# Idle TensorE products in the setup, and a later request of one x tile

**Trace summary.** The page is one execution under the profiler, slowest core; times in us unless marked ns, Lnnn a source line. Parts: engine busy times, 40 slices in busy tenths (PEclk is TensorE's granted clock), DMA queues, the critical chain, the costliest instruction groups (busy, mean ns, idle before and its releaser), DMA issues.

```text
span 409.2 us, 6631 instructions
## 1 busy us (share of the span) xinstructions
PE 388.9 (95%) x2178; PEld 256.6 (63%) x2178; DVE 310.4 (76%) x580; ACT 237.7 (58%) x328; POOL 127.3 (31%) x163
## 2 busy tenths in 40 slices
PE   2599999999999999999999999998999999999994
PEld 1478778878887887888788878873323333233331
DVE  6898769797877977877878876452777777877876
ACT  5965653755656647537556543533576666666562
POOL 6301001032112012011101201231567667666665
PEclk9989999999999999999999999999999999999999
DMA  5588969879889789899897897936489999999984
GB/s 113 165 255 272 299 205 319 269 194 345 231 238 327 218 253 307 227 287 270 235 321 236 224 339 214 291 70 167 129 291 263 274 292 271 267 288 285 276 285 175
DMA packets 94288, 102.13 MB, mean 250 GB/s; under 512 B 9142, under 2 KB 78014, under 8 KB 94254
## 3 DMA queue, kind: packets, MB, share of 16 engines
q1 hardware_dynamic: 61694, 85.55, 70.2%
q10 hardware_dynamic: 32560, 16.16, 14.4%
HBM read 67.77 MB, written 33.85 MB: 248 GB/s over the span
## 4 chain that ended last, share of the span: by engine, by line
PE 85%; ACT 4%; ACTq 3%; DMA 3%; DVE 2%; issue 2%; DVEq 0%
PE ps_y L933 34%; PE ps_y L1010 15%; PE ps_t L1018 14%; PE ps_y L930 7%; PE ps_y L939 7%; PE ps_t L875 6%; DMA xin<-in_x 2%; ACTq L493 1%; ACTq L235 1%; PE ps_k L882 1%; ACT L503 1%; DMA xc<-xin 1%; ACT L515 1%; DVE z L856 1%; ACT mag L515 1%
## 5 line engine op out<-in xcount | busy, mean ns | idle before, releaser
L933 PE MATMUL ps_y<-wh,xh 128*128 128x384 f32 (+2 forms) x320 | 110.1, 344 | 0.0
L605 ACT ACTIVATE wf<-ps_y,cols 128x512 f32<-128x512 f32 x128 | 77.6, 688 | 54.1 <-PE ps_y L1010 54.0
L933 PE MATMUL ps_y<-wl,xh 128*128 128x384 f32 (+2 forms) x320 | 104.8, 327 | 0.0
L933 PE MATMUL ps_y<-wh,xl 128*128 128x384 f32 (+2 forms) x320 | 104.4, 326 | 0.0
L482 POOL TENSOR_TENSOR z<-z,xc 128x512 f32<-128x512 f32 x63 | 80.0, 1270 | 45.0 <-DVE z L856 44.9
L520 ACT COPY xf<-ps_t 128x1024 f32<-128x1024 f32 x28 | 28.5, 1017 | 96.4 <-PE ps_t L875 96.4
L457 POOL TENSOR_TENSOR wb<-ws,cols 64x128 f32<-64x128 f32 x64 | 30.9, 482 | 154.8 <-DVE xin L785 104.7
L856 DVE SCALAR_TENSOR_TENSOR z<-ps_t,b_col,tmask 128x512 f32<-128x512 f32 x64 | 47.7, 747 | 31.7 <-PE ps_t L1018 31.7
L781 DVE TENSOR_TENSOR wl<-wf,wh 128x896 fp32r<-128x896 f32 x62 | 68.8, 1116 | 1.9 <-ACT wh L551 1.5
L742 DVE TENSOR_TENSOR xl<-xf,xh 128x1024 fp32r<-128x1024 f32 x30 | 37.0, 1234 | 38.4 <-ACT xh L529 38.0
L1010 PE MATMUL ps_y<-xc,wb 64*128 64x512 f32 x256 | 63.9, 615 | 1.7 <-DMA xc<-xin 1.0
(11 more groups left out here) (147 smaller groups left out, 319.2 us busy)
## 6 DMA issues: line engine op xcount, KB each, us to landing
wf<-kr SPq DMA_DIRECT2D x31, 1024.0 KB, 8.4
xcd<-xin SPq DMA_DIRECT2D x126, 128.0 KB, 5.9
out<-z SPq DMA_DIRECT2D x31, 512.0 KB, 5.3
xc<-xcd SPq DMA_DIRECT2D x30, 512.0 KB, 4.3
xin<-in_x ACTq DMA_DIRECT2D x116, 128.0 KB, 5.8
xin<-in_x SPq DMA_DIRECT2D x12, 128.0 KB, 3.1
wf<-kr SPq DMA_DIRECT2D x4, 256.0 KB, 4.4
ws<-in_L_cond_W_sess SPq DMA_DIRECT2D x2, 256.0 KB, 4.2
```

Of the source, the lines that this page charges most:

```text
L605: nc.scalar.activation(hid[:, k % 4, b, :], ps_h[:, k % 2, b, :], ACT.Gelu, bias=cols[:, k // 2, b:b + 1]).then_inc(hid_done, 1)
L933: last = nc.tensor.matmul(dst, v[:, xs, h, cols], lags(w, (2 * k + h) % 4, c, duos), start=(c == 0 and t == 0), stop=False)
```

**Old kernel.**

- time, median of 3 runs: 410.45 us (410.17 to 410.87)
- the profiled execution's own time: 410.99 us
- its span in the profile: 409.2 us
- TensorE busy: 388.9 us, 95% of the span
- VectorE, ScalarE, GpSimd busy: 76%, 58%, 31%
- eight transpositions of x of pair 3 (L875): from 19.30, over 1.35 us
- the two products of L908, 256 columns each: from 20.45, over 1.06 us
- transfers of x requested by SyncE between 8 and 26 us: 3.1 us from issue to landing (median)
- the four `wf` transfers of L342: 4.4 us from issue to landing (median)

**Task.**

```python
# x: (B=64, C=64, T=1024) f32
def _L0_cond_ref(u, log_dt, C, log_A_real, A_imag, D, length):
    dt = jnp.exp(log_dt)
    Cc = C[..., 0] + 1j * C[..., 1]
    A = -jnp.exp(log_A_real) + 1j * A_imag
    dtA = A * dt[:, None]
    Ct = Cc * (jnp.exp(dtA) - 1.0) / A
    K = 2.0 * jnp.einsum('hn,hnl->hl', Ct, jnp.exp(dtA[:, :, None] * jnp.arange(L))).real
    y = irfft(rfft(u, n=2 * L) * rfft(K, n=2 * L)[None], n=2 * L)[..., :L]   # causal convolution
    y = y + u * D[:, None]
    return y * (jnp.arange(L)[None, :] < length[:, None])[:, None, :]

def _L1_cond_ref(x, session_ids, channel_counts, seq_lens, W_sess, b_sess, W2, b2):
    xm = x * cmask[:, :, None]
    h = gelu(jnp.einsum('bct,bch->bht', xm, W_sess[session_ids]) + b_sess[session_ids][:, :, None])
    out = jnp.einsum('bht,hs->bst', h, W2) + b2[None, :, None]
    return out * tmask[:, None, :]

x = x + _L0_cond_ref(x, ...)
x = x + _L1_cond_ref(x, ...)
```

**Modification.** The requests of x of the fourth pair (`load_first_x(3)`) move behind the store of the first kernel rows. On TensorE eight products of the identity with itself, into an unused part of `ps_k`, are put between the transpositions of the first three pairs and `kernels(1)`; behind the transposition of the fourth pair, four such products of 128 columns take the place of one with 256 columns of `xf`.

```diff
@@ sync
             load_first_x(1)
+            sp.wait_ge(k_pad, 16)
+
+            store_kernels(0)
             load_first_x(3)
-            sp.wait_ge(k_pad, 16)
-
-            store_kernels(0)
             sp.wait_ge(k_stored, 16)
             for n in range(4):
                 to, own = (w.rearrange("p (m v t) -> p m v t", v=2, t=P)[:, :, 1 - n % 2, :]
@@ tensor
             kernels(0)
+            def idle_products(count):
+
+                for _ in range(count):
+                    nc.tensor.matmul(ps_k[:, 1, 0:P], ident[:], ident[:], start=True, stop=True)
+
             for k in range(1, HELD - 1):
                 transpose_x(0, k)
+            idle_products(8)
             kernels(1)
             pe.wait_ge(xf_done, 1)
             transpose_x(0, HELD - 1)
-            nc.tensor.matmul(ps_k[:, 1, 0:2 * P], ident[:], xf[:, 0, 0, 0:2 * P], start=True, stop=True)
+            idle_products(4)
```

More of the change, by code:

```diff
@@ L333, in _ @@
             load_first_x(1)
-            load_first_x(3)
             sp.wait_ge(k_pad, 16)
             store_kernels(0)
+            load_first_x(3)
             sp.wait_ge(k_stored, 16)
```

**Predicted.** TensorE, busy without a break from the first convolution, was taken as the bound: 410.45 + 1.2 - 1.0 = 410.65 us if the clock holds, 411.4 to 412.9 if it falls; forecast 411.1, 8 in 10 between 410.0 and 412.4.

**Outcome.** New time over old: 1.0055, so slower.

The change made the kernel slower: 413.34 us (median of 17 runs, 411.61 to 415.14) against 410.83 us (median of 17 runs of the kernel before, 409.46 to 413.25). The ratio is 1.0055, 95% interval 1.0038 to 1.0071, so 2.3 us of 410.8. The profiled executions have spans of 411.6 and 409.2 us.

A forecast was written before the change was run, and what follows sets the result against it.

The forecast's parts named there:

- the starting point: Time of the kernel before, on which the forecast's sum stood: 410.45 us.
- the size of wf's lateness: Ahead of the first convolution: wf requests wait for SyncE to issue four x transfers, so wf comes about 1.2 us later.
- the credit for the clock: First 15 products of the convolution: a full clock instead of 0.50 returns 1.0 us; even chance to hold.
- A size that did no harm here: TensorE before L888: the idle products fill over half of its gap of 1.91 us.
- The late x of the fourth pair: Fourth pair's x lands near 20.5 us, so its transpositions on TensorE start about 1 us late.
- The idle products and that transposition: On TensorE ahead of the convolution: both still fit before 22.6 us if the clock is full.
- A late start: TensorE is busy without a break from the first convolution, so its delay reaches the end nearly one for one.
- The forecast's way to a faster time: The wf transfer, freed from x traffic, is not later at all and the clock holds: 409.5 us.
- a falling clock: Transpositions and idle products run slowly, the convolution begins up to 1.9 us late, end between 411.4 and 412.9 us.

**Why the prediction was wrong.**

**The outcome and its cause.** The prediction was 411.1 us with a range to 412.4; the kernel takes 413.34, 0.55% more than before. The cause is that the first load of the Toeplitz rows, wf, lands 2.0 us later (its rounding begins at 21.92 us instead of 19.91), and the first convolution, which needs it, begins at 23.41 instead of 21.40. With the moved x requests alone the kernel was slower by the same 0.56% (0.35 to 0.78); with the idle products alone the ratio was 1.0000 (0.9977 to 1.0023). With nothing moved but a wait that lets the wf requests start at 17.83 it was slower by 0.36% (0.17 to 0.55). About 0.4 us of the miss is the starting point: the sum stood on 410.45 us from 3 runs, and the kernel before measured 410.83 over 17.

**The step that failed first: the size of wf's lateness.** The prediction read that SyncE issues the four x requests until 17.7, and took 1.2 us as the whole delay. The issuing was sized right: the wf requests began at 17.78, and when a mere wait started them at 17.83, with no x traffic ahead, rounding began 1.25 us late. What the sum left out is that wf then stands behind the packets of x. From the first wf request to the first rounding it took 3.39 us in the kernel before, 3.31 with the idle products alone and 3.33 with the wait, all with no x ahead; 3.96 with half of the x requests behind the store, 3.92 with all four moved and no idle products, and 4.14 in the changed kernel. So the x packets cost 0.5 to 0.8 us. With half of the requests moved, the wf requests began at 16.52 as before, and still rounding began 0.57 us late. 1.25 and 0.57 make 1.8 of the 2.0 us (the move alone had 1.8); that the two simply add is an estimate. The Trainium skill says in "DMA: Bandwidth & Descriptors", section "Queues, rings and completion order", that on each DMA engine descriptors are consumed in ring order; the 0.57 us agree, though no run tells waiting in the ring from sharing the engines with x. In the section "Issuing engines are not separate DMA queues" it calls the issuing time usually small beside the transfer itself. For one request the profiles agree (0.65 us to issue, 3.1 us to landing). But the wait for the store, which ended at 16.5, had room for two requests of 0.65 us and not for four, and so issuing made the larger part of wf's delay.

**The step that failed second: the credit for the clock.** The prediction subtracted 1.0 us for a full clock if it holds. It held in the profiled execution, and the first 15 products took 2.70 us instead of 3.51. But with the moved requests and no idle products they took 2.79 and ended at 26.42 instead of 26.11, and by the transposition at 54 us that lead was gone (55.46 against 55.56). The low stretch, which before lay over the first products of a convolution that began at 21.4, lay over a gap and the transposition ahead of it once the convolution began at 23.2. The two kernels are slower by 0.55% and 0.56%: no credit was due. Nor were the 3.51 us a fixed property of the kernel without idle products: with the mere wait the 15 products took about 2.8 us, with half of the move 4.82. The credit was taken from one execution. Idle products alone returned nothing that an uncertainty of 0.23% shows.

**A size that did no harm here.** The idle products were said to fill over half of the gap of 1.91 us. In the changed kernel they took 1.95 us and the product behind them began 0.27 us late, which the later wf covered. Alone, with wf in time, they took 2.65 us, as the clock rose only late in them, and pushed the convolution from 21.40 to 21.97 before it ran at full speed.

**What held.** The late x of the fourth pair was put at 20.5 us, and its transposition began at 20.63; the terms named (issue end at 17.7, plus 3.1, less 0.65) give 20.15, so the closeness is in part luck. The idle products and that transposition were over before `wl`, as forecast (22.6 against 23.3). Late x is not the cause: with x requested early and wf late by tiny requests ahead of it, the kernel was slower by 0.63% (0.37 to 0.89). A late start does reach the end nearly one for one. With the first product late by 1.24 us (the wait), 1.80 (the move alone), 2.01 (the change) and 2.68 (the tiny requests), the kernels were slower by 1.5, 2.3, 2.3 and 2.6 us; each of these times is uncertain by 0.7 to 1.1, and the starts are those of one execution each. The forecast's way to a faster time, wf freed from x traffic, is the opposite of what the move does: it puts the x packets directly in front of wf. The 411.4 to 412.9 us given for a falling clock were not worked out from the terms (1.9 us on 410.45 is 412.35), and the clock did not fall in the profiled execution.

**What is left open.** By the profiled executions the 2.4 us of longer span are made up of 1.09 us at the end of the convolution's first 15 products, 0.67 at a wait for x at 54 us (1.30 instead of 0.64), and 0.6 in the second stage, where two waits for `xc` of 0.5 us together appear. That this x wait takes any gain of TensorE back is refuted: the kernel with the idle products alone had no such wait. Why the wait grew was not settled: it was 0.70 us with the mere wait, 0.87 with the move alone. In the chain of waits the last x transfer ahead of it began at 45.80 instead of 43.75 us and took 9.63 instead of 9.91, so it was requested later and was not slower; what made ScalarE's queue issue it 2.05 us later, when TensorE was 1.1 late, no run shows. The `xc` waits did not appear with the move alone, and are no steady part of the cost.

**What to carry to other kernels.**

As this kernel shows it, a request moved ahead of a critical load costs twice: the time in which the queue's engine issues it, as far as it exceeds the wait that was there anyway, and the time of its packets in front of the load. Fill the wait behind a store only with as many requests as are issued before the store lands, and even then count the packets. Work that only keeps the clock up is worth what the following stretch loses to a low clock at the time when it will then start, not at the time when it starts now. One execution does not give that loss: the same 15 products took from 2.8 to 4.8 us in four kernels without such work.

**What the hardware showed unexpectedly.**

The moment at which the clock rises is not tied to the program. By the length of weight loads of one form (230 ns low, 140 high) and of the idle products (333 low, 192 high), it rose at about 16.5 us in the kernel before, and only at about 18.6 in the kernel with the idle products alone, though TensorE's work is the same in both up to 17.2 us. The same eight idle products took 1.95 us in the execution of the changed kernel, 2.65 alone, and 3.01 with the tiny requests. The Trainium skill, "TensorE: Matmul & The Clock Gate", section "What's actually happening", says that the monitor runs freely and does not reset when a kernel starts, and puts the variation of the switching point at 0.5 us either way; the free running agrees, and the 2.1 us seen here are more.

The granted clock that the profile shows ahead of its first change is not to be trusted. It says 1.00 for 14 to 16 us of the kernel before, but these are the transpositions there (the durations in ns are minimum, median, maximum):

```profile
L875 PEld LDWEIGHTS ps_y<-ident,xin x11: 183/230/230, 14.0 to 15.9; 128*128 128x128 f32 x11
L875 PE MATMUL ps_y<-ident,xin x10: 421/421/476, 14.0 to 15.9; 128*128 128x128 f32 x10
```

The same forms at full clock, from 20.6 us on in the changed kernel, are:

```profile
L875 PEld LDWEIGHTS ps_t<-ident,xin x24: 138/140/143, 20.6 to 56.2; 128*128 128x128 f32 x24
L875 PE MATMUL ps_t<-ident,xin x24: 272/273/299, 20.6 to 56.4; 128*128 128x128 f32 x24
```

Tiny requests are no light stand-in for large ones: four requests of 512 bytes, 4 bytes to a partition, went with a DMA share of 0.05 (0.8 of one of 16 engines) until after 19 us, and the 256 KB loads behind them came later than behind four x transfers of 128 KB (4.69 us from the first wf request to the rounding against 4.14).
